# Sums of squares of a layer norm: three bf16 parts and one-column matmuls in place of ones-matmuls and diagonals

## What was changed

`sqsum` is split into three bf16 parts: ACT rounds to bf16, POOL subtracts in place, ACT rounds the rest, POOL subtracts again and writes the third part. For each 128 nodes three matmuls, with the part as the stationary operand and one column of ones moving, write one column of sums. DVE reads four such columns with one operation. Half 0 is summed after the first Q instead of ahead of it. The matrix of ones, the diagonals and their sums are gone, and `parts` has a place for each half.

```diff
+        parts = sb("parts", [P, 3, CH, BANK], BF16)
...
-                def split_sum(h):
+                def first_part(h):
                     act.wait_ge(sqsum_set, n * CH * (HB - 1) + (h + 1) * (HB - 1))
...
+                    nc.scalar.activation(parts[:, 0, h, :], sqsum[:, h, :], ACT.Copy).then_inc(sum_first, 1)
+
+                def second_part(h):
+                    act.wait_ge(sum_rest, n * CH + h + 1)
+                    nc.scalar.activation(parts[:, 1, h, :], sqsum[:, h, :], ACT.Copy).then_inc(sum_second, 1)
...
                     if t == HB + 1:
-                        split_sum(0)
-                split_sum(1)
+                        first_part(0)
+                    elif t == T - 2:
+                        second_part(0)
+                first_part(1)
+                second_part(1)
...
                 for h in range(CH):
-                    pool.wait_ge(sum_hi, n * CH + h + 1)
-                    nc.gpsimd.tensor_tensor(parts[:, 1, :], sqsum[:, h, :], parts[:, 0, :].bitcast(F32),
-                                            ALU.subtract).then_inc(sum_lo, 1)
+                    pool.wait_ge(sum_first, n * CH + h + 1)
+                    nc.gpsimd.tensor_tensor(sqsum[:, h, :], sqsum[:, h, :], parts[:, 0, h, :],
+                                            ALU.subtract).then_inc(sum_rest, 1)
+                    pool.wait_ge(sum_second, n * CH + h + 1)
+                    nc.gpsimd.tensor_tensor(parts[:, 2, h, :], sqsum[:, h, :], parts[:, 1, h, :],
+                                            ALU.subtract).then_inc(sum_third, 1)
...
                 def node_sums(h):
                     dve.wait_ge(sum_done, n * CH + h + 1)
-                    for j in range(h * KH, (h + 1) * KH):
-                        i = j % KH
-                        nc.vector.scalar_tensor_tensor(diagonal[:, i, :],
-                                                       banks[SUM_BANK[h]][:, i * P:(i + 1) * P], 1.0 / DH,
-                                                       ident[:], ALU.mult, ALU.mult,
-                                                       accum_out=sumsq[:, j:j + 1]).then_inc(sumsq_set, 1)
-                    dve.wait_ge(sumsq_set, n * K + (h + 1) * KH)
-                    nc.vector.tensor_scalar(meansq[:, h * KH:(h + 1) * KH], sumsq[:, h * KH:(h + 1) * KH], EPS, None,
-                                            ALU.add).then_inc(meansq_set, 1)
+                    nc.vector.tensor_scalar(meansq[:, h * KH:(h + 1) * KH], banks[SUM_BANK[h]][:, 0:KH], 1.0 / DH,
+                                            EPS, ALU.mult, ALU.add).then_inc(meansq_set, 1)
...
                 def sum_squares(h):
-                    pe.wait_ge(sum_lo, n * CH + h + 1)
+                    pe.wait_ge(sum_third, n * CH + h + 1)
                     pe.wait_ge(relu_set, n * T + HB + SUM_BANK[h] - Z_BANK[0] + 1)
-                    for part in range(2):
-                        mm = nc.tensor.matmul(banks[SUM_BANK[h]][:, :], ones[:], parts[:, part, :],
-                                              start=(part == 0), stop=(part == 1))
+                    for i in range(KH):
+                        for part in range(3):
+                            mm = nc.tensor.matmul(banks[SUM_BANK[h]][:, i:i + 1], parts[:, part, h, i * P:(i + 1) * P],
+                                                  ones16[:], start=(part == 0), stop=(part == 2))
                     mm.then_inc(sum_done, 1)

-                sum_squares(0)
-                for j in range(K):
+                for j in range(K):
+                    if j == 1:
+                        sum_squares(0)
                     if j == PAIRS:
                         sum_squares(1)
```

More of the change, by code:

```diff
@@ L84, in graph_kernel @@
         junk = sb("junk", [P, C])
-        diagonal = sb("diagonal", [P, KH, P])
         beta_cols = sb("beta_cols", [P, HB, P])
@@ L93, in graph_kernel @@
         mean_w = sb("mean_w", [P, P])
-        ones = sb("ones", [P, P], F32R)
         scaled_lo = sb("scaled_lo", [P, 2, D])
@@ L97, in graph_kernel @@
         whole = sb("whole", [P, 2, D])
-        parts = sb("parts", [P, 2, BANK], F32R)
+        parts = sb("parts", [P, 3, CH, BANK], BF16)
         gcol = sb("gcol", [P, HB])
@@ L109, in graph_kernel @@
         dinv = sb("dinv", [P, K])
-        sumsq = sb("sumsq", [P, K])
         meansq = sb("meansq", [P, K])
@@ L129, in graph_kernel @@
         ident_zero, ident_set, half_set = sem("ident_zero"), sem("ident_set"), sem("half_set")
-        mean_set, ones_set = sem("mean_set"), sem("ones_set")
+        mean_set = sem("mean_set")
         ident16_set, ones16_set = sem("ident16_set"), sem("ones16_set")
@@ L149, in graph_kernel @@
         relu_set, square_set, sqsum_set = sem("relu_set"), sem("square_set"), sem("sqsum_set")
-        sum_hi, sum_lo, sumsq_set, meansq_set = sem("sum_hi"), sem("sum_lo"), sem("sumsq_set"), sem("meansq_set")
+        sum_first, sum_rest, sum_second, sum_third = (sem("sum_first"), sem("sum_rest"), sem("sum_second"),
+                                                      sem("sum_third"))
+        meansq_set = sem("meansq_set")
         nvar_set, veps_set, rstd_set = sem("nvar_set"), sem("veps_set"), sem("rstd_set")
@@ L297, in graph @@
                     nc.scalar.activation(dinvT[:], banks[7][0:K, 0:P], ACT.Copy).then_inc(dinvT_set, 1)
-                def split_sum(h):
+                def first_part(h):
                     act.wait_ge(sqsum_set, n * CH * (HB - 1) + (h + 1) * (HB - 1))
[L301 to L305, removed]
+                    if not first:
+                        act.wait_ge(sum_done, (n - 1) * CH + h + 1)
+                    nc.scalar.activation(parts[:, 0, h, :], sqsum[:, h, :], ACT.Copy).then_inc(sum_first, 1)
+                def second_part(h):
+                    act.wait_ge(sum_rest, n * CH + h + 1)
+                    nc.scalar.activation(parts[:, 1, h, :], sqsum[:, h, :], ACT.Copy).then_inc(sum_second, 1)
                 if first:
@@ L371, in _ @@
             nc.gpsimd.memset(w2[:, :, D:D + 1], 1.0 / DH).then_inc(mean_set, 1)
-            nc.gpsimd.memset(ones[:].bitcast(F32), 1.0).then_inc(ones_set, 1)
             pool.wait_ge(half_set, 1)
@@ L705, in _ @@
             pe.wait_ge(mean_set, 2)
-            pe.wait_ge(ones_set, 1)
             pe.wait_ge(ident16_set, 1)
@@ L839, in graph @@
                     mm.then_inc(q_done, 1)
-                pe.wait_ge(sumsq_set, (n + 1) * K)
+                pe.wait_ge(meansq_set, (n + 1) * CH)
                 for j, blocks in P_ORDER:
```

## The computation

```python
H = (adj != 0); w = adj[0, :]
conv(x, W, b) = D^-1 H B^-1 H^T (x @ W^T) + b      # D from H and w, B = column sums of H
h = relu(conv(x, W1, b1))                          # 1024 x 512
h = (h - mean(h)) * rsqrt(var(h) + 1e-5) * gamma + beta
y = conv(h, W2, b2) + x
out = layernorm(x + y)
```

## Where the time went without the edit

| what | value |
|---|---|
| time, median of 3 runs | 726.81 us (726.39 to 728.16) |
| profiled execution: own time, span | 727.24 us, 725.4 us |
| PE busy (matmuls) | 708.1 us, 98% |
| DVE / ACT / POOL busy | 514.2 / 334.4 / 263.4 us |
| chain that ended last | PE 97% |
| ones-matmuls, line 825, 32 of them | 12.4 us busy |
| diagonals on DVE, line 626, 64 of them | 14.6 us busy |

### Its profile

One profiled execution on the slowest core, in us unless ns is written; L12 is line 12 of the kernel. 1 busy time (PEld: TensorE's weight loads), 2 busy tenths in 40 slices (PEclk: granted clock), 3 DMA queues, 4 the chain that ended last, 5 costly groups with the idle time before them and its releaser, 6 DMA issues.

```text
span 725.4 us, 10195 instructions
## 1 busy us (share of the span) xinstructions
PE 708.1 (98%) x2993; PEld 544.9 (75%) x2993; DVE 514.2 (71%) x1258; ACT 334.4 (46%) x658; POOL 263.4 (36%) x327
## 2 busy tenths in 40 slices
PE   5999999999999999999999999999999999999995
PEld 4775888668886788858888588876888678885884
DVE  4759677796687876777767767678677796674626
ACT  4615375244743357252661627515365244734332
POOL 0321553035430463404442055411553035440544
PEclk9999999999999999999999999999999999999998
DMA  8519502664028530286104760166502751001001
GB/s 314 186 59 233 173 1 55 164 154 151 1 58 231 110 121 0 70 240 167 43 0 131 196 193 0 4 181 163 173 0 58 198 120 29 0 30 58 2 0 59
DMA packets 88564, 74.88 MB, mean 103 GB/s; under 512 B 69208, under 2 KB 69856, under 8 KB 88544
## 3 DMA queue, kind: packets, MB, share of 16 engines
q1 hardware_dynamic: 88544, 74.64, 37.4%
HBM read 51.52 MB, written 8.42 MB: 83 GB/s over the span
## 4 chain that ended last, share of the span: by engine, by line
PE 97%; DMA 1%; DVE 1%; issue 0%; POOL 0%; ACT 0%; POOLq 0%; SPq 0%; DVEq 0%
PE bank L846 16%; PE bank L857 16%; PE bank L762 16%; PE bank L837 15%; PE bank L817 15%; PE bank L755 14%; PE bank L736 2%; PE bank L825 1%; DMA adj_sb<-in_adj 1%; PE bank L716 1%; PE bank L745 0%; DMA dinv_row<-degrees 0%; PE bank L774 0%; PE bank L729 0%; DVE H L424 0%
## 5 line engine op out<-in xcount | busy, mean ns | idle before, releaser
L846 PE MATMUL bank<-feat,H 128*128 128x512 f32 x512 | 119.0, 392 | 0.0
L762 PE MATMUL bank<-HT,mid 128*128 128x512 f32 x512 | 118.1, 390 | 0.0
L857 PE MATMUL bank<-mid,HT 128*128 128x512 f32 x512 | 117.4, 389 | 0.0
L837 PE MATMUL bank<-w,hidT 128*128 128x257 f32 x512 | 113.9, 379 | 0.0
L817 PE MATMUL bank<-vT,w 128*128 128x512 f32 x256 | 111.3, 592 | 1.0 <-DVE vT L537 1.0
L762 PEld LDWEIGHTS bank<-HT,mid 128*128 128x128 f32 x512 | 96.0, 188 | 20.4 <-issue 0.4
L857 PEld LDWEIGHTS bank<-mid,HT 128*128 128x128 f32 x512 | 96.1, 188 | 19.9
L846 PEld LDWEIGHTS bank<-feat,H 128*128 128x128 f32 x512 | 96.1, 188 | 19.9
L837 PEld LDWEIGHTS bank<-w,hidT 128*128 128x128 f32 x512 | 96.9, 189 | 14.9
L755 PE MATMUL bank<-feat,H 128*128 128x512 f32 x448 | 102.7, 389 | 0.0
L312 ACT ACTIVATE hidT<-bank,b1col 128x512 f32<-128x512 f32 x64 | 43.9, 685 | 126.0 <-PE bank L817 126.0
(11 more groups left out here) (75 smaller groups left out, 787.8 us busy)
## 6 DMA issues: line engine op xcount, KB each, us to landing
adj_sb<-in_adj SPq DMA_DIRECT2D x64, 512.0 KB, 5.1
x_sb<-in_x SPq DMA_DIRECT2D x32, 256.0 KB, 3.3
out<-resid SPq DMA_DIRECT2D x32, 256.0 KB, 2.8
w_row<-in_adj SPq DMA_DIRECT2D x8, 512.0 KB, 6.3
dinv_row<-degrees SPq DMA_DIRECT2D x8, 512.0 KB, 5.2
HT<-H SPq DMA_TRANSPOSE x56, 4.5
w<-in_w2t SPq DMA_DIRECT2D x1, 512.0 KB, 5.9
w<-in_w1t SPq DMA_DIRECT2D x1, 512.0 KB, 6.0
```

What stands on the lines that cost most here:

```text
L762: mm = nc.tensor.matmul(banks[g][:, :], mid[:, k, part * D + b * P:part * D + (b + 1) * P], HT[:, k, h * BANK:(h + 1) * BANK], start=(k == ...
L837: mm = nc.tensor.matmul(banks[Q_BANK[j]][:, 0:D + 1], hidT[:, b, j * P:(j + 1) * P], w2[:, b, :], start=(b == 0), stop=(b == HB - 1))
L846: mm = nc.tensor.matmul(banks[P_BANK[j]][:, :], H[:, k, j * P:(j + 1) * P], feat[:, k, :], start=(k == 0), stop=(k == K - 1))
L857: mm = nc.tensor.matmul(banks[S_BANK[j]][:, :], HT[:, k, j * P:(j + 1) * P], mid[:, k, :], start=(k == 0), stop=(k == K - 1))
```

## Forecast, written ahead of the run

The PE queue, busy for 98% of the span, was taken to bound the kernel. A loss of 0.7 to 1.1 us per graph over seven graphs, 5 to 8 us, gave 733 us, range 728 to 738.

## Timing with the edit

The edit cost 1.6% of the run time.

The changed kernel takes 738.99 us (median of five runs, 738.77 to 739.45) where the kernel before takes 726.81 us (five runs too): a ratio of 1.0164 with a 95% interval of 1.0150 to 1.0178. The profiled spans are 737.4 and 725.4 us. The mean granted TensorE clock was 0.998 and 0.997 of full speed in these two executions, so the clock is not what differs.

The account below looks back on a forecast made before the run.

Parts of the forecast that it names:

- What the small matmuls give back: PE queue at the sums: 12 one-column matmuls cost about 0.3 us; a graph saves 0.7 us were nothing else changed.
- Half 0 would wait and gain nothing: PE after the first Q: half 0's third part ready near 414.8, the queue arrives near 414.0.
- Half 1's third part would be late: ACT and POOL ahead of the fifth Q: third part at 420.9, fifth Q at 421.2, not 420.5: 0.7 us lost.
- the hold of half 0's new subtraction on DVE: POOL's new subtraction (413.5 to 414.7) can hold DVE's next mask by 0.4 us, and with it half 1's chain.
- The sum: Whole loss: 0.7 to 1.1 us per graph for seven graphs, 5 to 8 us.
- The late roots: POOL's first reciprocal root queues behind the fourth subtraction, shifting the later stores alike; no separate size given.
- The last graph: Last of eight graphs: little DVE work in the way, so the loss is counted for seven graphs only.
- The other side: Short bf16-operand subtractions, neither sum making PE's queue wait: 8 times 0.7 us less, about 721 us; faster 0.10.

## Looking back

### Why the prediction had the cause and missed the size

The main cause of the measured outcome: splitting half 1's sums into three bf16 parts takes four serial steps on ACT and POOL instead of two, half 0's own third part delays their start, and the last of them ends after TensorE has come to the sum. In a middle graph half 1's last part is written 10.06 us after the last weight load of Z, the stage ahead of the sums (7.05 before), and the queue of weight loads stands for 1.79 us. With the second rounding and second subtraction of half 1 alone left out, the kernel took 726.97 us, as much as the kernel before (ratio 1.0001, 0.9992 to 1.0011), instead of 738.99 us.

- **What the small matmuls give back.** It was said that they would save 0.7 us per graph if nothing else changed, at 0.3 us for twelve. This held: the next load came 0.29 us after the first of twelve, and with both halves split into two parts only (16 small matmuls) the kernel took 722.22 us beside 727.16 us for the kernel before, some 0.6 us per graph. A pair of a weight load and a one-column matmul thus took some 24 ns. The Trainium skill, page TensorE: Matmul & The Clock Gate, section Back-to-back issue gap, has an issue floor of about 25 ns for matmuls of 1 to 64 columns; the trace agrees to within 1 ns.
- **Half 0 would wait and gain nothing.** The wait came, 0.60 us where about 0.8 was forecast. It is the smaller part of what three parts cost: with only half 1 in two parts half 0 still waited 0.59 us, and the time was that of the kernel before. With half 0 in two parts as well it was 722.22 us, 4.8 us less, so half 0's third part took back about what the change saves with two parts (4.9 us), and no more.
- **Half 1's third part would be late.** It was put at 4.2 us after its squares are added up; it took 428.09 - 423.81 = 4.3 us. The single steps moved against each other: the first subtraction took 1.57 us rather than 1.27, starting 0.13 us after a mask (the operation that makes H from adj) on DVE, and the second 1.15 us. The price of 0.7 us per graph for these steps held: with half 0 alone in two parts, which leaves out the hold described next, a graph took 87.53 us, 0.68 more than before.
- **The step that failed: the hold of half 0's new subtraction on DVE.** It was sized at up to 0.4 us, on a mask. In the trace of the kernel before, though, the row sum on DVE is followed by an addition of half 1's squares (at 413.71), and the mask comes only after that (at 414.32). In the changed kernel it was this addition that was held: it started 0.24 us after POOL's subtraction had begun and took 1.63 us where it took 0.68 before. Half 1's squares were complete 0.82 us later in the graph than before (5.78 against 4.96 us). With half 0 alone split into two parts, so that the second subtraction is left out, the additions were back at 685 ns on average, the kernel took 731.70 us, 7.3 us less than with three, and a graph took 0.97 us less (87.53 against 88.50). The Trainium skill, page SBUF — State Buffer, section Who interferes with whom, says that a DVE instruction with two SBUF inputs contends with a GpSimd instruction that reads SBUF, that the shared port pair is an exclusive lock, and that the order of issue decides who blocks. The trace agrees in kind: the addition's end at 421.47 lies 0.54 us behind the subtraction's end at 420.93, so most of the 0.68 us that it takes alone came after the subtraction.
- **The sum.** 0.7 to 1.1 us per graph was forecast and 1.65 us measured: 0.68 for half 1's longer chain, as forecast, and 0.97 for the hold (the difference to the run without half 0's third part), of which at most 0.4 was in the forecast.
- **The late roots.** That the first reciprocal root queues behind half 1's second subtraction, and shifts the stores of Q alike, was said and holds. It makes the loss stubborn: with half 1's sum moved two Qs later TensorE no longer waited there, and the kernel took 739.79 us, since P, the stage that reads the scaled Q, then waited 13.5 us in all for low parts of Q. With the first root put ahead of half 1's subtractions as well, it took 732.90 us, and P waited 5.9 us.
- **The last graph.** That it would lose little held for half 1, whose sum had no wait there.
- **The other side** (faster, about 721 us, if subtractions with a bf16 operand are short) did not come about. They are shorter, 1.16 instead of 1.27 us, but four steps remain.

### What to carry to other kernels

Cheaper matmuls can cost more than they save if their operands take more serial steps on other engines: compare the time at which the last part is ready with the time at which the matmul queue arrives, and give the half with the least slack the shortest preparation. When a late result has two users (here the sum on TensorE and, through POOL's order, the roots), moving one user only moves the wait; look for the second before reordering. And when an operation is added to POOL, check which DVE instruction runs at that moment, and in which chain it stands: held instructions stretch and do not show as idle.

### What the runs showed of the hardware beyond what was expected

- A held DVE instruction appears in the trace as a longer instruction, with no idle time before it: the addition reads 1.63 us beside 0.68, and the row sum beside a POOL subtraction reads 2.19 us beside 1.22.
- The hold works in both directions: POOL's subtraction took 1.57 us when it started 0.13 us after a DVE mask, and 1.16 us when DVE's row sum started 0.05 us after it (417.67).
- POOL subtracted a 128x512 block in 1.16 us when the second operand was bf16, and in 1.27 us in the kernel before, where all operands were 4 bytes wide.
- PE's busy time hardly moved, 708.1 to 708.0 us, although its matmuls waited 11.8 us more for the sums: the span grew, and the busy total is no sign of it.
